# Attention of two graphs in every odd step, output products one graph later

## What was changed

Attention leaves the even steps. In every odd step s TensorE makes the attention of graph s - 5 and right behind it that of graph s - 4. The output product, the output's sum and its store are those of graph s - 5 in every step, and one step more is run at the end. The turns of the four banks are now counted over two steps, six uses in an even one and eight in an odd one. ScalarE rounds the first graph's attention before its copy of the values and the second one's behind it, and VectorE makes both low parts before the bias of the scores. The transfer of odd graphs is still issued near the start of ScalarE's (even) step, that of even graphs in the middle of its (odd) step, behind the second copy of queries and keys.

```diff
@@ -27,15 +27,18 @@
 
 
 
-USES = ["av", "h_t", "qk0", "o", "qk1", "qk2", "v"]
-
-AHEAD = {"av": -4, "h_t": 4, "o": -4, "v": 2}
+
+EVEN_USES = ["h_t", "qk0", "o", "qk1", "qk2", "v"]
+ODD_USES = ["av0", "av1", "h_t", "qk0", "o", "qk1", "qk2", "v"]
+USES = [(0, name) for name in EVEN_USES] + [(1, name) for name in ODD_USES]
+
+AHEAD = {"av0": -5, "av1": -4, "h_t": 4, "o": -5, "v": 2}
 
 EXP_ORDER = [t * 4 + j for half in (0, 2) for t in range(3) for j in (half, half + 1)]
 
 
 def turn(step, name):
-    return step * len(USES) + USES.index(name)
+    return step // 2 * len(USES) + USES.index((step % 2, name))
 
 
 def first_of(step):
@@ -170,6 +173,10 @@
         def in_bank(step, name):
             return ps_turn[turn(step, name) % BANKS]
 
+        def av_bank(graph):
+
+            return in_bank(first_of(graph) + 5, f"av{graph % 2}")
+
         def by_tile(bank):
             return bank[:, 0:width].rearrange("p (t n) -> p t n", t=tiles)
 
@@ -206,8 +213,8 @@
             def step(s):
                 if there(s + 3):
                     load_adj(s + 3)
-                if there(s - 4):
-                    store(s - 4)
+                if there(s - 5):
+                    store(s - 5)
                 if there(s + 10):
                     load_x(s + 10)
                 if there(s - 1):
@@ -233,7 +240,7 @@
             load_adj(2)
             for graph in range(6, 10):
                 load_x(graph)
-            for s in range(graphs + 4):
+            for s in range(graphs + 5):
                 step(s)
             for place in range(RING):
                 sp.wait_ge(s_stored[place], DMA * (graphs // RING))
@@ -324,10 +331,11 @@
             def bank(s, name):
 
                 before = turn(s, name) - BANKS
-                while before >= turn(-4, USES[0]):
-                    step, n = before // len(USES), USES[before % len(USES)]
+                while before >= turn(-4, EVEN_USES[0]):
+                    odd, n = USES[before % len(USES)]
+                    step = before // len(USES) * 2 + odd
                     if made(step, n):
-                        if n == "av":
+                        if n in ("av0", "av1"):
                             pe.wait_ge(s_o_lo, step + AHEAD[n] + 1)
                         elif n == "o":
                             pe.wait_ge(s_out, step + AHEAD[n] + 1)
@@ -401,9 +409,9 @@
                         if t == tiles - 1:
                             last.then_inc(s_scores, 1)
 
-            def attend(s):
-                graph = s + AHEAD["av"]
-                ps = bank(s, "av")
+            def attend(s, name):
+                graph = s + AHEAD[name]
+                ps = bank(s, name)
                 pe.wait_ge(s_moved[graph % 2], landed(graph, 2))
                 pe.wait_ge(s_v_out, graph + 1)
                 for t in range(tiles):
@@ -426,15 +434,16 @@
 
             def step(s):
                 pair_ahead = there(first_of(s) + PAIR)
-                if there(s - 4):
-                    attend(s)
+                if s % 2 and there(s - 5):
+                    attend(s, "av0")
+                    attend(s, "av1")
                 if there(s):
                     make_scores(s)
                 if there(s + 4):
                     transpose_h(s)
                 if pair_ahead:
                     project_qk(s, 0)
-                if there(s - 4):
+                if there(s - 5):
                     project_out(s)
                 if pair_ahead:
                     project_qk(s, 1)
@@ -443,7 +452,7 @@
                     project_v(s)
 
             pe.wait_ge(s_constants, 4)
-            for s in range(-4, graphs + 4):
+            for s in range(-4, graphs + 5):
                 step(s)
 
 
@@ -510,24 +519,25 @@
                 act.dma_start(attn_t[:, b, :, :, :].rearrange("p i h n -> p (i h n)"),
                              aside[place]).then_inc(s_moved[b], DMA)
 
-            def round_o(s):
-                graph = s + AHEAD["av"]
+            def round_o(graph):
                 act.wait_ge(s_av, graph + 1)
 
                 wait(act, s_o, graph - 1)
-                nc.scalar.activation(o_hi[:, graph % 2, :, :], by_tile(in_bank(s, "av")),
+                nc.scalar.activation(o_hi[:, graph % 2, :, :], by_tile(av_bank(graph)),
                                      ACT.Copy).then_inc(s_o_hi, 1)
 
             def step(s):
                 pair_ahead = there(first_of(s) + PAIR)
                 if there(s - 1):
                     exponentials(s - 1, (11,))
-                if there(s - 3):
+                if s % 2 == 0 and there(s - 3):
                     fetch(s - 3)
-                if there(s - 4):
-                    round_o(s)
+                if s % 2 and there(s - 5):
+                    round_o(s - 5)
                 if there(s + 1):
                     copy_v(s)
+                if s % 2 and there(s - 4):
+                    round_o(s - 4)
                 if there(s + 4):
                     round_h(s)
                 if there(s):
@@ -538,6 +548,9 @@
                     exponentials(s, range(1, 7))
                 if pair_ahead:
                     copy_qk(s, 1)
+
+                if s % 2 and there(s - 3):
+                    fetch(s - 3)
                 if there(s):
                     exponentials(s, (7, 8))
                 if pair_ahead:
@@ -632,10 +645,9 @@
                                                in1=inverse[:, b, :], op0=ALU.is_gt,
                                                op1=ALU.mult).then_inc(s_factor, 1)
 
-            def rest_of_o(s):
-                graph = s + AHEAD["av"]
+            def rest_of_o(graph):
                 dve.wait_ge(s_o_hi, graph + 1)
-                nc.vector.tensor_tensor(o_lo[:, graph % 2, :, :], by_tile(in_bank(s, "av")),
+                nc.vector.tensor_tensor(o_lo[:, graph % 2, :, :], by_tile(av_bank(graph)),
                                         o_hi[:, graph % 2, :, :].bitcast(F32),
                                         ALU.subtract).then_inc(s_o_lo, 1)
 
@@ -657,8 +669,9 @@
                     factors(s - 1)
                 if there(s + 7):
                     mean(s + 7)
-                if there(s - 4):
-                    rest_of_o(s)
+                if s % 2 and there(s - 5):
+                    rest_of_o(s - 5)
+                    rest_of_o(s - 4)
                 if there(s):
                     for j in range(quads):
                         bias_scores(s, j)
@@ -686,7 +699,7 @@
             first_statistics(5)
             rest_of_weight("v")
             rest_of_h(-2)
-            for s in range(-1, graphs + 4):
+            for s in range(-1, graphs + 5):
                 step(s)
                 if s == 0:
                     rest_of_weight("o")
```

## What the kernel has to compute

```python
h = jnp.maximum(_layernorm(x, axis=-1), 0.0)
q = (h @ Wq.T).reshape(B, N, NUM_HEADS, HEAD)
k = (h @ Wk.T).reshape(B, N, NUM_HEADS, HEAD)
v = (h @ Wv.T + bv).reshape(B, N, NUM_HEADS, HEAD)
a = jnp.einsum('bnhd,bmhd->bhnm', q, k) * SCALE + adj[:, None, :, :]
pad_mask = jnp.all(a == 0, axis=-1)
a = jnp.where(pad_mask[..., None], -jnp.inf, a)
a = jnp.nan_to_num(jax.nn.softmax(a, axis=-1))
o = jnp.einsum('bhnm,bmhd->bnhd', a, v).reshape(B, N, HIDDEN)
return x + o @ Wo.T + bo
```

## Where the time went without the edit

| | |
|---|---|
| median of three runs | 1139.64 us (1138.72 to 1140.11) |
| profiled execution, its own time | 1139.07 us |
| its span in the trace | 1137.3 us |
| TensorE busy | 1101.1 us (97%) |
| VectorE busy | 1056.5 us (93%) |
| ScalarE busy | 893.7 us (79%) |
| GpSimd busy | 827.6 us (73%) |
| attention products (L412), TensorE | 111.8 us, mean of one 279 ns |
| chain of waits | TensorE 93%, VectorE 2%, all else 1% or less each |

### Profiler output for the unedited kernel

The page is one execution under the profiler, slowest core; times in us unless marked ns, Lnnn a source line. Parts: engine busy times, 40 slices in busy tenths (PEclk is TensorE's granted clock), DMA queues, the critical chain, the costliest instruction groups (busy, mean ns, idle before and its releaser), DMA issues.

```text
span 1137.3 us, 37771 instructions
## 1 busy us (share of the span) xinstructions
PE 1101.1 (97%) x12288; PEld 1023.0 (90%) x12288; DVE 1056.5 (93%) x4228; ACT 893.7 (79%) x3845; POOL 827.6 (73%) x1161
## 2 busy tenths in 40 slices
PE   5899999999999999999999999999999999999985
PEld 5789999999999999999999999999999999999974
DVE  3899999999999999999999999999999999999993
ACT  3788788888887887887887888888888878878871
POOL 4587777777777777777777777777777777777661
PEclk9999999999999999999999999999999999999996
DMA  5277877877887777767777777777777777787675
GB/s 183 74 240 229 249 244 236 254 231 242 239 243 236 255 233 244 250 232 247 245 227 251 247 232 248 242 236 254 231 245 255 225 246 252 224 247 239 201 247 175
DMA packets 149539, 265.28 MB, mean 233 GB/s; under 512 B 16480, under 2 KB 132960, under 8 KB 149344
## 3 DMA queue, kind: packets, MB, share of 16 engines
q1 hardware_dynamic: 130912, 162.19, 41.8%
q10 hardware_dynamic: 18432, 100.67, 31.8%
HBM read 136.97 MB, written 125.83 MB: 231 GB/s over the span
## 4 chain that ended last, share of the span: by engine, by line
PE 93%; DVE 2%; DMA 1%; ACT 1%; issue 1%; SPq 1%; POOL 1%; POOLq 0%; ACTq 0%; DVEq 0%
PE ps_turn L349 70%; PE ps_scores L397 10%; PE ps_turn L412 9%; PE ps_turn L362 5%; DVE scores L598 1%; ACT probs L497 1%; DMA x_in<-in_x 1%; DMA aside<-turned 0%; POOL probs L278 0%; DVE out_rows L648 0%; DVE turned L616 0%; SPq L183 0%; SPq L217 0%; DVE max_abs L607 0%; ACT qk_t L474 0%
## 5 line engine op out<-in xcount | busy, mean ns | idle before, releaser
L497 ACT ACTIVATE probs<-scores,minus_max 128x128 f32<-128x128 f32 x1536 | 601.9, 397 | 91.9 <-DVE minus_max L598 91.9
L278 POOL TENSOR_TENSOR probs<-probs,factor 128x512 f32<-128x512 f32 x384 | 388.8, 1040 | 274.0 <-DVE factor L631 274.0
L598 DVE CUSTOM_DVE_ANT_0 scores<-ps_scores,adj_in 128x128 f32<-128x128 f32 x1536 | 333.8, 286 | 4.7 <-PE ps_scores L397 4.5
L497 ACT ACTIVATION_READ_ACCUMULATOR probs<-scores,minus_max 128x1 f32 x1536 | 299.6, 195 | 0.0
L616 DVE STREAM_TRANSPOSE turned<-probs 128x1536 f32<-128x1536 f32 x128 | 226.6, 1770 | 2.7 <-POOL probs L278 2.7
L607 DVE TENSOR_REDUCE max_abs<-scores 128x12 f32<-128x1536 f32 x128 | 221.9, 1733 | 0.0
L349 PE MATMUL ps_turn<-h_hi,w_k_hi 128*128 128x256 f32 x576 | 166.8, 290 | 4.9 <-DVE h_lo L585 4.9
L349 PE MATMUL ps_turn<-h_hi,w_q_hi 128*128 128x256 f32 x576 | 167.7, 291 | 3.3 <-DVE h_lo L585 3.3
L349 PE MATMUL ps_turn<-h_hi,w_q_lo 128*128 128x256 f32 x576 | 163.2, 283 | 0.0
L349 PE MATMUL ps_turn<-h_lo,w_q_hi 128*128 128x256 f32 x576 | 163.0, 283 | 0.0
L349 PE MATMUL ps_turn<-h_hi,w_k_lo 128*128 128x256 f32 x576 | 162.4, 282 | 0.0
(11 more groups left out here) (50 smaller groups left out, 2363.9 us busy)
## 6 DMA issues: line engine op xcount, KB each, us to landing
aside<-turned SPq DMA_DIRECT2D x512, 192.0 KB, 5.4
attn_t<-aside ACTq DMA_DIRECT2D x128, 768.0 KB, 5.6
x_in<-in_x SPq DMA_DIRECT2D x128, 192.0 KB, 5.3
out_rows_dram<-out_rows SPq DMA_DIRECT2D x128, 192.0 KB, 2.3
adj_in<-in_adj SPq DMA_DIRECT2D x128, 64.0 KB, 5.4
w_q<-in_L_gnn_Wq SPq DMA_DIRECT2D x1, 576.0 KB, 5.6
w_k<-in_L_gnn_Wk SPq DMA_DIRECT2D x1, 576.0 KB, 6.6
w_v<-in_L_gnn_Wv SPq DMA_DIRECT2D x1, 576.0 KB, 7.7
```

The costliest lines, as they stand in the source:

```text
L278: nc.gpsimd.tensor_tensor(probs[:, b, of, :], probs[:, b, of, :], factor[:, b, of].unsqueeze(2).to_broadcast([128, quads, nodes]), ALU.mul ...
L497: last = nc.scalar.activation(probs[:, b, h, :], scores[:, b, h // quads, h % quads, :], ACT.Exp, scale=-1.0, bias=minus_max[:, b, h // qu ...
L598: last = nc.vector.tensor_tensor_reduce(out=scores[:, graph % 2, t, j, :], in0=ps_scores[j][:, t * nodes:(t + 1) * nodes], in1=adj_in[:, p ...
```

## Forecast, written ahead of the run

TensorE was taken to set the pace (busy 97% of the span), VectorE close behind. The sum was 1139.6 - 11 (passages saved) + 3 (end and uneven steps) = 1131.6 us; predicted 1131.5 us, between 1125 and 1140 us.

## Measured

The kernel needs nearly the same time, 0.44% less.

The changed kernel takes 1135.01 us (median of six runs, 1133.18 to 1137.01) against 1139.88 us for the kernel before on the same chip (1138.72 to 1141.53). The ratio is 0.9956, with a 95% interval of 0.9944 to 0.9969: 0.44% faster. The profiled execution took 1133.18 us, the shortest of the six, with a span of 1131.4 us against 1137.3 us.

What follows compares the result with a forecast made beforehand.

Steps and rivals of the forecast that it cites:

- Each entry to and exit from a block of attention has a price: TensorE, around attention: entering after the last value product costs 0.09 us extra, leaving to the scores 0.18 us extra.
- 0.126 us per pair and not 0.18 us: TensorE, steady part: one passage into and out of attention less in two steps saves 0.18 us per pair, 11 us over 62.
- the estimate that one more block of attention in a row costs 0.61 us: TensorE: a second attention block behind the first costs 0.61 us (24 records at 0.025 us), one alone 0.88 us.
- VectorE gives back what it loses in the odd step: VectorE: two low parts before the scores' bias add 0.56 us in the odd step; the lighter even step gives that back.
- The counter-case: VectorE cannot give it back; 0.3 us lost per pair beyond idle time, about 1147 us; chance of slower by over 0.2%: 0.15.
- the 3 us that the forecast itself had put at the end: Loss set against the gain: 1.6 us at the end plus 1.5 us allowed for uneven steps, entered as 3 us.
- Fetches move too, but their slack is microseconds: Transfers bringing in attention's data: the change moves them, but they have microseconds of slack; no cost was entered.
- 1.6 us for one output product behind another: TensorE, kernel's end: the last graph's output product stands behind that of the graph before, nine products of 0.18 us.
- 1.5 us for uneven steps: An allowance of 1.5 us against the gain because odd and even steps are uneven.

## Looking back

### Why the prediction was right in direction and too large in size

**The main cause.** The change gains because TensorE enters and leaves a block of attention products once in two steps and no longer twice. The kernel runs at TensorE's pace before and after, without a wait of TensorE in the steady part, and two steps fell from 16.97 us to 16.84 us: 848.3 us to 842.0 us for 100 steps. Over the whole kernel that is about 8 us; 3.5 us of it are given back at the end, and 4.9 us are left (1139.9 us to 1135.0 us). That the blocks must be neighbours was shown by putting the three transposes of the next input between them with all else unchanged: the kernel took 1154.0 us, 0.33 us more in two steps. Of these, 0.14 us are the gain undone, the two blocks apart; 0.18 us are the transposes, which now have attention on both sides and not scores and products.

**Each entry to and exit from a block of attention has a price: right.** The forecast read it from the starts: 0.18 us from one value product to the next, but 0.27 us to the attention behind the last one. In the changed kernel the scores of an even step pay the same 0.27 us, as forecast. The Trainium skill, "TensorEngine Tiling (Array Packing)", section "Key Properties", says that changing the tiling mode, not just the tile, drains TensorE. The trace agrees as far as the gaps go: attention runs in 128x32 tiles, scores in 32x128, the products in 128x128. From value products to attention there are 0.09 us extra, and a block of attention takes 0.793 us with scores behind it but 0.654 us with another attention block behind it; at the border between the two blocks the starts are 0.11 us apart, as inside a block.

**Its size: wrong, 0.126 us per pair and not 0.18 us.** The step that failed is the estimate that one more block of attention in a row costs 0.61 us; it costs 0.654 us (1.447 us for the pair less 0.793 us for one alone). The forecast took the mean distance from one of the block's 24 records to the next, (0.86 - 0.28) / 23 = 0.025 us, times 24. But the records start in fours, 7 ns apart within a four and 0.11 us from one four to the next, so a block costs six times 0.11 us. The 23 distances hold only five of the six gaps between fours. The pair thus saves 2 x 0.793 - 1.447 = 0.139 us, and the products of the odd step take 0.02 us more, which was not explained. Over 62 pairs that is 7.8 us and not 11 us.

**VectorE gives back what it loses in the odd step: right.** The counter-case was that it cannot, since its second low part waits for ScalarE's rounding. That low part does wait, 0.19 us, but in the two steps read VectorE idles 0.34 us against 0.36 us before, and TensorE waits for nothing. The counter-case's 1147 us is 1139.6 - 11 + 62 x 0.3 and left out the 3 us that the forecast itself had put at the end.

**"Fetches move too, but their slack is microseconds": wrong as a reason.** The fetch is the transfer that brings the squares in for attention. The forecast looked at when the data is needed, and not at where the issue stands in ScalarE's order. With the fetch of the even graphs at the start of the step the kernel took 1151.2 us, 1% slower than before the change. There the fetch waits for the first attention of the pair, and the rounding of that same attention stands behind its issue; in the step read it starts 0.75 us later than in the changed kernel. VectorE starts its bias 0.75 us later, TensorE waits 0.17 us for a bank, and TensorE's share of the chain of waits falls from 93% to 36%. With the fetch placed right behind the second rounding, where it was issued only 0.4 us later, beside a running copy, it took 1135.0 us. The Trainium skill, "DMA: Bandwidth & Descriptors", section "Anatomy of one DMA — SWDGE (gpsimd) path", says that any semaphore wait happens on the issuing sequencer before dispatch; the trace agrees for this transfer of ScalarE's: it was issued 1.25 us after the start of the pair, and the rounding behind it was 0.75 us late. So the pairing with the fetch left at the start of the step made the kernel slower, and the moved fetch is a needed part of the change.

**The end: 3.5 us and not 3 us, near by luck.** The forecast had 1.6 us for one output product behind another, and 1.5 us for uneven steps as an allowance that no row bore out. The 3.5 us are made up otherwise. First, the last attention is now 9.5 us ahead of the end, and was 7.4 us: 2.1 us. Its 18 output products take 4.76 us from the first start to the last, where nine took 1.46 us, since most of them ran at the 1.2 GHz level, 0.32 us from one to the next and not 0.18 us; 1.15 us come back, since the first of them starts 1.44 us after the last attention and not 2.59 us, without the wait of 1.31 us that stood between. Second, VectorE reaches the squares of the last graph 70.4 us after the scores of graph 120, and did so after 68.7 us: another 1.7 us. The bias of the last graph is already 1.7 us late. It stands behind two low parts, and the second one waits 0.72 us for ScalarE's rounding of a pair that takes 2.7 us at the 1.2 GHz level. From the squares to the last attention the changed kernel is 0.3 us shorter. The 1.7 us are not easily won back: with the last scores and their bias ahead of the pair, and an output product between the last two attentions, the bias was as early as before, but VectorE's next output sum waited 1.22 us for TensorE, the first of the last two fetches came 5.0 us later, and the kernel took 1136.7 us.

The sum with the measured terms is 1139.9 - 7.8 + 3.5 = 1135.6 us, where 1135.0 us was measured; the six runs of the changed kernel spread over 3.8 us.

### What to carry to other kernels

Where TensorE changes between tilings, count the changes per step and put blocks of the same tiling side by side; price one from the distance between record starts at the border against the same distance inside a block, not from a mean. Then follow the engines behind it: a block of two makes them lumpy, and an engine with 0.2 us of idle time in a step can take that only if nothing that waits, a transfer's issue included, stands ahead of the work that it is waiting for. Put such an issue where the engine ahead of it has work running, not where the engine sits idle behind the same wait.

### What the runs showed of the hardware

Three transposes take 0.30 us between scores and products but 0.48 us between two attention blocks. The first product behind them has their own 128x128 tiling, attention has 128x32: that border costs 0.18 us, where the one from value products to attention costs 0.09 us. A change of tiling has no single price.

A transfer that waits on ScalarE holds up the activations behind it, also when it moves nothing that they need. With the issue (0.33 us in the trace) between the end of the attention and the rounding that waited for it, the rounding came 0.75 us later and the whole kernel took 16 us more; with the issue beside a running copy, nothing was lost.

TensorE's granted clock fell to the 1.2 GHz level for a part of the last 50 us (a mean of 0.79 of 2.4 GHz, in the kernel before as well), where TensorE waits between its products, in the changed kernel for up to 9 us. At that level the products of an output product started 0.32 us apart and not 0.18 us.
